# Scattering expert results to token order, with eight row buffers and a transposed first expert layer

## What was changed

The expert results are no longer stored by tile and gathered by token. Each row of `sorted_x` gets two more columns that hold its token number (padding rows hold numbers behind the tokens), and GpSimd scatters each finished tile's rows by these numbers into `y_rows`, which is in token order. The final stage then loads each batch with one plain transfer, all sixteen issued at once into sixteen places. The row loads use eight buffers with a semaphore each instead of two. The first expert layer is computed with the middle units on partitions: VectorE copies the expert's first-layer weights to one of two fixed buffers, and four matmuls take those as stationary operand and the transposed rows as moving operand, so the four transposes and VectorE's copy after the GELU are gone. `sorted_y` is no longer filled with zeros; the zero fill of `sorted_x` now writes 512-byte rows, and a fill of the two extra columns is added. The final stage's loops and more of the expert stage's turns are unrolled.

```diff
+    W = D + 2
-        xf_all = sb("xf_all", [P, B, T])
+        xf_all = sb("xf_all", [P, B, NC, W])
...
-        sorted_x = nc.dram_tensor("sorted_x", [ROWS, D], fp32, kind="Internal").ap()
-        sorted_y = nc.dram_tensor("sorted_y", [ROWS, D], fp32, kind="Internal").ap()
+        sorted_x = nc.dram_tensor("sorted_x", [ROWS, W], fp32, kind="Internal").ap()
+        unused = sb("unused", [P, ROWS // P, W - D], mybir.dt.int32)
+        y_rows = nc.dram_tensor("y_rows", [B * T + ROWS, D], fp32, kind="Internal").ap()
...
-                for table in (sorted_x, sorted_y):
-                    rows = table.rearrange("(p r) d -> p (r d)", p=P)
-                    for k in range(0, ROWS // P * D, len_zeros):
-                        sp.dma_start(rows[:, k:k + len_zeros], zeros).then_inc(s_late, 16)
+                rows = sorted_x.rearrange("(p r) w -> p r w", p=P)
+                for k in range(0, PER_P, BLOCK):
+                    sp.dma_start(rows[:, k:k + BLOCK, 0:D], zeros).then_inc(s_late, 16)
+                sp.dma_start(rows[:, :, D:W], unused[:].bitcast(fp32)).then_inc(s_late, 16)
...
-        x_in = [flat(dA[0])[:, k * D:(k + 1) * D] for k in range(2)]
+        AHEAD = 8
+        x_in = [flat(t)[:, 1024 + k * W:1024 + (k + 1) * W] for t in (dA[0], H[0]) for k in range(AHEAD // 2)]
...
-        hid_t = [flat(H[1])[:, k * HC * P:(k + 1) * HC * P] for k in range(2)]
+        w_up = [flat(H[1])[:, k * HC * P:(k + 1) * HC * P] for k in range(2)]
...
             def _(sp):
...
                     if ahead:
                         first = sp.value_load(first_i[0:1, bass.ds(i + 1, 1)], min_val=0, max_val=ROWS - P)
-                        if up and down:
-                            sp.wait_ge(S["e_turned"], at("e_turned", 0))
-                        sp.dma_start(x_in[1 - q], rows_of(sorted_x, first)).then_inc(s_in[1 - q], 16)
-                    if store:
-                        first = sp.value_load(first_i[0:1, bass.ds(i - 2, 1)], min_val=0, max_val=ROWS - P)
-                        sp.wait_ge(S["e_y"], before_last("e_y"))
-                        sp.dma_start(rows_of(sorted_y, first), y_o[q]).then_inc(s_out[q], 16)
+                        if not isinstance(i, int) or i >= AHEAD - 1:
+                            sp.wait_ge(s_out[1 - q], emptied)
+                        sp.dma_start(x_in[(slot + 1) % AHEAD], rows_of(sorted_x, first)).then_inc(s_in[(slot + 1) % AHEAD], 16)
...
+            def _(pool):
+                def turn(i, q, slot, ahead, up, down, store, fresh):
+                    before_last = counts(pool, i, -2)
+                    if store:
+                        ids = x_in[(slot - 2) % AHEAD][:, D:D + 1].bitcast(mybir.dt.int32)
+                        pool.wait_ge(S["e_y"], before_last("e_y"))
+                        nc.gpsimd.indirect_dma_start(y_rows, bass.IndirectOffsetOnAxis(ap=ids, axis=0), y_o[q], None).then_inc(s_out[q], 16)
...
             def _(dve):
...
                     if ahead:
+                        e = dve.value_load(expert_i[0:1, bass.ds(i + 1, 1)], min_val=0, max_val=E - 1)
+                        if down:
+                            dve.wait_ge(S["e_up"], last("e_up"))
+                        nc.vector.tensor_copy(w_up[1 - q], w1[:, bass.ds(e, 1), :].rearrange("p a h -> p (a h)"))
                         dve.wait_ge(S["e_turned"], at("e_turned"))
                         nc.vector.tensor_copy(x_t[1 - q], pb[:, 0:P]).then_inc(S["e_xt"], 1)
-                    if down:
-                        dve.wait_ge(S["e_ht"], last("e_ht"))
-                        nc.vector.tensor_copy(hid_t[1 - q], turn_bank[1 - q][:]).then_inc(S["e_htc"], 1)
...
             def _(pe):
...
+                    if up:
+                        pe.wait_ge(S["e_xt"], at("e_xt"))
+                        for c in range(HC):
+                            ins = mm(up_bank[q][:, c * P:(c + 1) * P], w_up[q][:, c * P:(c + 1) * P], x_t[q],
+                                     start=True, stop=True)
+                        ins.then_inc(S["e_up"], 1)
                     if down:
                         pe.wait_ge(S["e_gelu"], last("e_gelu"))
                         for c in range(HC):
-                            ins = nc.tensor.transpose(turn_bank[1 - q][:, c * P:(c + 1) * P], hid[1 - q][:, c * P:(c + 1) * P], ident[:])
-                        ins.then_inc(S["e_ht"], 1)
-                    if up:
-                        pe.wait_ge(S["e_xt"], at("e_xt"))
-                        mm(up_bank[q][:], x_t[q], w1[:, bass.ds(e, 1), :].rearrange("p a h -> p (a h)"), start=True, stop=True).then_inc(S["e_up"], 1)
-                    if down:
-                        pe.wait_ge(S["e_htc"], last("e_htc"))
-                        for c in range(HC):
-                            ins = mm(y_bank[1 - q][:, 0:D], hid_t[1 - q][:, c * P:(c + 1) * P], w2[:, bass.ds(e_last, 1), c, :].rearrange("p a d -> p (a d)"),
+                            ins = mm(y_bank[1 - q][:, 0:D], hid[1 - q][:, c * P:(c + 1) * P], w2[:, bass.ds(e_last, 1), c, :].rearrange("p a d -> p (a d)"),
                                      start=c == 0, stop=c == HC - 1)
                         ins.then_inc(S["e_down"], 1)
...
         with nc.Block() as block:
             @block.sync
             def _(sp):
+                for b in range(B):
+                    sp.dma_start(y_tok[b], y_rows[b * T:(b + 1) * T].rearrange("(c p) d -> p c d", p=P)).then_inc(s_back[b], 16)
+                for b in range(B):
+                    at = counts(sp, b)
+                    sp.wait_ge(S["f_out"], at("f_out"))
+                    sp.dma_start(out[b], ot[b % 2]).then_inc(s_store[b % 2], 16)
...
-            @block.gpsimd
-            def _(pool):
-                for b in range(B):
-                    q, at = b % 2, counts(pool, b, -2)
-                    if b >= 2:
-                        pool.wait_ge(s_back[q], b // 2 * 32)
-                    pool.wait_ge(S["f_turned"], at("f_turned"))
-                    for c in range(NC):
-                        nc.gpsimd.indirect_dma_start(y_tok[q][:, c * D:(c + 1) * D], None, sorted_y,
-                                                     bass.IndirectOffsetOnAxis(ap=place[:, b * NC + c:b * NC + c + 1], axis=0)).then_inc(s_back[q], 16)
...
             def _(dve):
+                nc.vector.tensor_copy(gates, mods[:, 5]).then_inc(S["f_gate"], 1)
+                dve.wait_ge(S["f_gate"], 3)
+                for b in range(B):
+                    q, at = b % 2, counts(dve, b)
+                    if b >= 2:
+                        dve.wait_ge(s_store[q], b // 2 * 16)
+                    dve.wait_ge(S["f_turned"], at("f_turned"))
+                    nc.vector.scalar_tensor_tensor(ot[q], ring[q][:, 0:T], gates[:, b:b + 1], x_all[:, b], ALU.mult, ALU.add).then_inc(S["f_out"], 1)
...
             def _(pe):
+                for b in range(B):
+                    q, at = b % 2, counts(pe, b)
+                    if b >= 2:
+                        pe.wait_ge(S["f_out"], at("f_out", -1))
+                    pe.wait_ge(s_back[b], 16)
+                    for c in range(NC):
+                        last = nc.tensor.transpose(ring[q][:, c * P:(c + 1) * P], y_tok[b][:, c], ident[:])
+                    last.then_inc(S["f_turned"], 1)
```

More of the change, by code:

```diff
@@ L213, in adaln_block @@
         late_loads = [(w1[:], io["w1"].rearrange("e d h -> d e h")), (w2[:], io["w2"].rearrange("e (c p) d -> p e c d", p=P))]
[L215 to L218, removed]
+        PER_P = ROWS // P
+        BLOCK = 4 * NC
+        zeros = xf_all[:, B - 4:B, :, 0:D].rearrange("p b c d -> p (b c) d")
+        LATE = 16 * (len(head_loads) + len(late_loads) + PER_P // BLOCK + 1)
+        assert PER_P % BLOCK == 0
         with nc.Block() as block:
@@ L239, in _ @@
                 nc.gpsimd.memset(zeros, 0.0)
+                nc.gpsimd.iota(xf_all[:, :, :, D:W].bitcast(mybir.dt.int32).rearrange("p b c a -> p (b c) a"),
+                               pattern=[[P, C], [0, W - D]], base=0, channel_multiplier=1)
+                nc.gpsimd.iota(unused[:], pattern=[[1, PER_P], [0, W - D]], base=B * T, channel_multiplier=PER_P)
                 nc.gpsimd.memset(w_proj[:], 0.0)
@@ L384, in adaln_block @@
         s_mrow = ctx.enter_context(nc.semaphore("s_mrow"))
-        for name in ("e_turned", "e_xt", "e_up", "e_gelu", "e_ht", "e_htc", "e_down", "e_y",
+        for name in ("e_turned", "e_xt", "e_up", "e_gelu", "e_down", "e_y",
                      "f_turned", "f_gate", "f_out"):
@@ L477, in scatter_tokens @@
             pool.wait_ge(s_pos, group + 1)
-            rows = xf_all[:].rearrange("p b t -> p (b t)")
             for c in range(*GROUPS[group]):
                 nc.gpsimd.indirect_dma_start(sorted_x, bass.IndirectOffsetOnAxis(ap=place[:, c:c + 1], axis=0),
-                                             rows[:, c * D:(c + 1) * D], None).then_inc(s_sort, 16)
+                                             xf_all[:, c // NC, c % NC], None).then_inc(s_sort, 16)
```

(108 more changed lines are left out.)

## The program it belongs to

```python
def _moe_mlp(x, gate_w, gate_b, w1, w2):       # E = 8, D = 128, HID = 512
    xf = x.reshape(b * n, d)
    logits = xf @ gate_w + gate_b
    one_hot = jax.nn.one_hot(jnp.argmax(logits, axis=-1), E, dtype=xf.dtype)
    h = jax.nn.gelu(jnp.einsum('td,edh->teh', xf, w1), approximate=True)
    y = jnp.einsum('teh,ehd->ted', h, w2)
    return jnp.einsum('te,ted->td', one_hot, y).reshape(b, n, d)
...
x = x + gb * _L0_ffn_ref(h, ...)               # gb: one gate per batch and channel
```

## Baseline

| | us |
|---|---|
| time, median of 3 | 1466.76 |
| profiled execution, its own time | 1466.13 |
| span in the profile | 1464.2 |
| busy: TensorE / VectorE / ScalarE / GpSimd | 1110.0 / 1004.2 / 809.0 / 489.0 |
| first row transpose of the expert stage | starts 1273.05 |
| last result copy of the expert stage | ends 1413.87 |
| first gather of the final stage | starts 1416.78 |

### Profiler output for the unedited kernel

The page is one execution under the profiler, slowest core; times in us unless marked ns, Lnnn a source line. Parts: engine busy times, 40 slices in busy tenths (PEclk is TensorE's granted clock), DMA queues, the critical chain, the costliest instruction groups (busy, mean ns, idle before and its releaser), DMA issues. The chain is left out here.

```text
span 1464.2 us, 17650 instructions
## 1 busy us (share of the span) xinstructions
PE 1110.0 (76%) x4972; PEld 550.3 (38%) x4973; DVE 1004.2 (69%) x1387; ACT 809.0 (55%) x1527; POOL 489.0 (33%) x290
## 2 busy tenths in 40 slices
PE   1246777889898888989888888989788575477852
PEld 0122343444444344444434444444333222255531
DVE  2048989889898888989898888989883430322222
ACT  0156665677786777777676767768643233122210
POOL 2025464334343433434343433434330070100026
PEclk8559977889898898989899998989796555599985
DMA  9400000000000000000000000000000010011113
GB/s 313 179 0 1 0 22 16 8 23 1 23 2 20 14 8 22 0 22 0 22 9 13 20 2 22 0 22 4 18 16 8 23 49 3 14 36 39 39 42 94
DMA packets 54642, 42.91 MB, mean 29 GB/s; under 512 B 8258, under 2 KB 48722, under 8 KB 54610
## 3 DMA queue, kind: packets, MB, share of 16 engines
q1 hardware_dynamic: 52562, 38.34, 9.0%
q0 software_dynamic: 2048, 4.20, 1.0%
HBM read 12.23 MB, written 17.30 MB: 20 GB/s over the span
## 5 line engine op out<-in xcount | busy, mean ns | idle before, releaser
L573 POOL TENSOR_TENSOR H<-H,c_s 128x1024 f32<-128x1024 f32 x128 | 317.8, 2499 | 398.3 <-DVE H L845 398.3
L1051 PE MATMUL bank<-H,ident 128*128 128x512 f32 x512 | 282.9, 685 | 12.8 <-POOL H L573 12.5
L845 DVE TENSOR_TENSOR_SCAN H<-dA,H 128x2048 f32<-128x2048 f32 x64 | 285.4, 4460 | 0.2
L642 ACT ACTIVATE dA<-dt_s,zero,a_neg 128x255 f32<-128x255 f32 x512 | 260.2, 588 | 12.6 <-DVE dt_s L974 12.1
L631 ACT ACTIVATE PT<-bank,zero 128x512 f32<-128x512 f32 x256 | 175.1, 684 | 122.5 <-PE bank L1083 120.6
L857 DVE TENSOR_REDUCE mx<-bank 128x2 f32<-128x512 f32 x256 | 175.2, 684 | 73.9 <-PE bank L1070 70.4
L838 DVE TENSOR_TENSOR H<-u_s,bank 128x512 f32<-128x512 f32 x256 | 160.8, 678 | 10.9 <-PE bank L1051 6.6
L1083 PE MATMUL bank<-stack 51*128 51x256 bf16 x512 | 111.1, 302 | 58.9 <-ACT PT L631 45.6
L1051 PEld LDWEIGHTS bank<-H,ident 128*128 128x128 f32 x512 | 105.8, 222 | 121.3 <-issue 99.5
L1070 PE MATMUL bank<-stack 48*128 48x256 bf16 x512 | 108.9, 296 | 35.3 <-DVE mx L857 35.0
L1036 PE MATMUL bank<-bc,pick 96*128 96x256 bf16 x512 | 101.0, 286 | 33.1 <-DVE H L838 26.8
(11 more groups left out here) (217 smaller groups left out, 1539.9 us busy)
## 6 DMA issues: line engine op xcount, KB each, us to landing
stack<-qk_p SPq DMA_DIRECT2D x384, 32.0 KB
sorted_x<-xf_all SPq DMA_DIRECT2D x10, 512.0 KB
sorted_y<-xf_all SPq DMA_DIRECT2D x10, 512.0 KB
dA<-sorted_x SPq DMA_DIRECT2D x40, 64.0 KB, 1.8
sorted_y<-dA SPq DMA_DIRECT2D x40, 64.0 KB, 1.6
x_all<-in_x SPq DMA_DIRECT2D x1, 2048.0 KB
w<-in_w SPq DMA_DIRECT2D x1, 2048.0 KB
out<-y_s SPq DMA_DIRECT2D x16, 128.0 KB, 1.7
```

The lines of the kernel that those rows point to most:

```text
L573: tt(h, h, c.to_broadcast([P, NH, 2, T]), ALU.mult).then_inc(S["hc"], 1)
L642: last = nc.scalar.activation(dA[g % 2][:, j * U + n, 1:T], dt_u[:, j, 1:T], ACT.Exp, bias=zero[:], scale=a_neg[:, j, unit * U + n:unit * ...
L845: nc.vector.tensor_tensor_scan(flat, dA[g % 2][:].rearrange("p z t -> p (z t)"), flat, 0.0, ALU.mult, ALU.add).then_inc(S["scan"], 1)
L1051: last = mm(yb[:], ident[:], Hv[g % 2][:, :, n], start=g == 0 and n == 0, stop=g == NU - 1 and n == U - 1)
```

## On the chip

Change in run time: -4.3%.

The changed kernel takes 1401.01 us (median of 4 runs, 1400.76 to 1402.87) against 1466.09 us (median of 4, 1462.26 to 1467.46): ratio 0.9566, 95% interval 0.9548 to 0.9584. The forecast was 1424 us, in a range of 1408 to 1442.

| stretch, us | before | after | difference |
|---|---|---|---|
| start to the pipeline's first product | 56.8 | 66.1 | +9.3 |
| pipeline, to the first scatter of the late sort | 1206.4 | 1206.8 | +0.4 |
| late sort, to the first row transpose | 9.8 | 9.8 | 0.0 |
| expert stage, to the last result copy | 140.8 | 83.6 | -57.3 |
| to the first gather or plain load of results | 2.9 | 4.9 | +2.0 |

What follows compares the result with a forecast made beforehand. TensorE was taken to set the expert stage and GpSimd's row of gathers the final stage, with nothing long beside them. 1466.8 - 29 (expert stage) - 15 (final stage) + 1.5 gave about 1424 us, range 1408 to 1442.

Steps and rivals of the forecast that it cites:

- the middle transposes: Expert stage, TensorE: transposes of the middle units, 0.62 us a tile, 24.6 us in all, removed by the change.
- nearly all row waits: Expert stage, TensorE: of 35.9 us waiting for row loads, 23 us fall inside the stage; nearly all of these go.
- Its way to the other side: Expert stage: scatters held back by VectorE's copies, over 9 us per tile pair, 4.7 us a tile, 1475 us; slower 0.04.
- what is left is 1.15 + 1.15 + 0.33 = 2.63 us a tile: Expert stage, TensorE: first layer, second layer and row transpose added as one tile's time after the change.
- 7 us of fill and drain: Expert stage: fill and drain take the 40 tiles from 105 us to about 112 us, 29 us less than before.
- The term of 105 us: Expert stage: the tiles at 2.63 us each, before fill and drain.
- credited eight buffers: Expert stage, row loads: with eight row buffers nearly all of the 23 us of row waits inside the stage go.
- Forecast 32 us: Final stage: sixteen plain loads replace 32 gathers; the end takes about 32 us instead of 47, 15 us less.
- forecast 10: Final stage: 10 us in which the loads fill the queue ahead of the first stores.
- 1.35: Final stage: time per block for 14 blocks behind the first stores, 19 us in all.
- "1 us around" a store: Final stage, two output buffers: 1 us around each 1.7 us store, for two blocks.
- the forecast 1 to 2: Late stages: one or two microseconds go back for scatters landing after the last tile and for unrolled code.

## Afterwards

### Why the prediction was right about the side and wrong about the size

**Main cause.** The kernel went from 1466.09 to 1401.01 us mainly because the expert stage went from 140.8 to 83.6 us, and that needed two parts of the change together. With only the new row path (eight buffers, the scatter on GpSimd in place of SyncE's stores, trips of eight turns in place of four) and the first layer in its old form, the stage took 126.8 us; with only the new first layer in the kernel before it took 118.5 us. Alone the parts save 14.0 and 22.3 us, together 57.3: 21 us more than their sum. A tile has to satisfy two chains. One is TensorE's turn: 2.94 us in steady tiles with the transposes and VectorE's copy in its middle, 1.90 us without. The other is the row path: in the kernel before, the load of a tile's rows stands on SyncE behind the store of an earlier result, and with the layer shortened alone it is 3.4 us from the end of that result's copy to the row transpose that waits for it, and 5.8 us for a round of two tiles, 2.9 us each. Shortening one leaves the other in charge. The longer trips are worth some 3 us of the 14.0 by estimate, too little to account for the 21.

The final stage, 47.4 to 27.8 us, gave another 19.6 us. It goes with the plain loads in token order: it took 27.9 us with the new rows and the old layer, and 47.5 us with the new layer alone. A later start took 9.3 us back.

**Right: that both stages gain, and that nothing holds the scatters.** The prediction let the middle transposes and nearly all row waits go; the trace after has no row wait behind the first tiles (13.6 us, of which 12.9 lie ahead of the first). Its way to the other side, scatters held back by VectorE's weight copies, did not come: the scatters take 0.95 to 1.05 us, and TensorE did not wait for them. The weight copies were 0.49 us long on average beside scatters and 0.43 us in the kernel with the new layer but no scatters. The Trainium skill says, on the page SBUF — State Buffer, section SBUF: two separate sides, that GpSimd can't write descriptors while VectorE copies fp32 from SBUF to SBUF in its two-port mode. Copies and scatters that are both longer side by side agree with that, but a long block did not show: the longest copy took 0.67 us, and about 0.1 us a tile came out of slack. The price of that way did not add up either: 4.7 us a tile is 188 us for the stage, 47 more than before, and with 15 us less in the final stage the time is about 1499 us, not 1475.

**Wrong: the tile's floor.** The step that failed is "what is left is 1.15 + 1.15 + 0.33 = 2.63 us a tile". It added the mean busy times of the matmuls of two layers and a row transpose. Those bars overlap: a layer's eight products last 1.06 us as a bar and give way to the next after 0.89. The measured tile is 0.11 + 0.90 + 0.89 = 1.90 us, and 40 times that is 76 us, with 7.6 us of fill, loop ends and drain 83.6. The prediction's 7 us of fill and drain came near that, though some 3 us of the 7.6 are tiles at the ends of the loop's trips, which it did not have. The term of 105 us should have been 76, and this error of 29 us is larger than the miss of the whole, 23 us. The sum could have been tried on the kernel before: 1.15 + 1.08 + 0.62 + 0.33 = 3.18 us a tile and 23 us of row waits make 150 us for a stage that took 140.8. The trace of before held the better number: its second layer's weight loads were busy 39.8 us for the same 320 loads, its row transposes' 5.8 us, so two such layers and the transposes give 85.4 us. Its rows, from 1180 us to the end:

```profile
L1443 PEld LDWEIGHTS bank<-w,H 128*128 128x128 f32 x320 | 39.8, 195 | 32.9 <-issue 32.9
...
L1431 PEld LDWEIGHTS bank<-ident,dA 128*128 128x128 f32 x40 | 5.8, 144 | 45.0 <-DMA dA<-sorted_x 35.4 <-issue 8.0 <-DVE dA L1404 1.7
```

That it came so close is in part luck, for these bars overlap a little too: in the changed kernel the weight loads' groups sum to 86.5 us (40.8 + 39.8 + 3.0 + 2.9) in a stage of 83.6. The Trainium skill says, on the page Perfetto Trace Analysis, section Identifying the Most-Contended Engine, that the busy time of matmuls is a poor measure of how close a kernel is to roofline, because they are pipelined, and that the busy share of weight loads is a good one. This case agrees: weight loads were busy 52% of the stage before and 94% after, matmuls 80% and 96%.

**Wrong: what the rows waited for.** The prediction credited eight buffers. In the changed kernel with its loads held to two tiles ahead the stage stayed at 83.5 us. Depth did not do it; what is left is SyncE without the stores. That kernel also had SyncE's turns written out without a loop, so what the loop costs SyncE is not separated from it. With the stores still on SyncE and the new layer, SyncE waited for results in only 12.5 of 80 us; the rest, about 2.5 us a tile by estimate, is its own turn, longer than TensorE's 1.90. The eight buffers also keep each tile's token numbers until its scatter is done. Fewer buffers were not tried, nor eight with the stores still on SyncE.

**Missed: the start.** The prediction priced nothing ahead of the expert stage; it put the fill at nothing without a reason. But the barrier ahead of the pipeline waits for SyncE to issue the fill, and the fill in 512-byte rows takes SyncE longer, 39.1 against 20.4 us for the same 5 MB, in both kernels behind the last input loads, with 3.5 us for the extra columns; leaving out the second table's fill gives back 12.8. The pipeline started 9.3 us later. With the fill moved behind the barrier it started 31.9 us earlier than in the changed kernel, and the time fell by 32.0 us to 1369.02.

**Close: the final stage.** Forecast 32 us, measured 27.8. The first store lands 11.1 us after the first load (forecast 10), and the fourteen blocks behind take 1.13 us each (2.26 for two), not 1.35: the "1 us around" a store was 0.53, VectorE's 0.49 with a few hundredths. The 2.0 us between the stages were in the range of the forecast 1 to 2.

In sum, the expert stage gave 57.3 us where 29 were forecast, the final stage 19.6 where 15 were, 2.0 us went back between the stages where 1.5 were forecast, and the 9.3 us of the later start were not in the sum; 0.4 us is in the pipeline, which lay between 1201.7 and 1210.0 us in the six traces. By luck the missed start hid a third of the stage's error.

### What to carry to other kernels

Price a dense stream of matmuls by the distance from start to start, or, less exactly, by the busy time of its weight loads; adding the bars of overlapping matmuls put 2.63 us where 1.90 was possible. Try such a sum first on a stage whose time is known. When a stage has two chains of nearly equal length, a part of a change that is tried alone shows only the distance to the other chain: here 14 us for the rows, 22 for the layer, and 57 for both. And a transfer that nobody needs for a thousand microseconds is still on the path when a barrier waits for its issue.

### What the runs showed that was not expected

- The DMA engines moved the fills at 412 GB/s in 4 KB pieces and at 145 GB/s in 512-byte rows at a stride of 520 bytes. Whether the size or the stride makes the difference was not tried.
- With VectorE's copy in the middle of TensorE's turn, time is also lost behind the wait for it: the next row transpose begins 1.35 us after the second layer's start, without the copy 0.89, for the same eight products. That the register loads behind the wait are what fills the gap was not shown.
- The start with the changed fill varied, 63.3, 63.6 and 66.1 us in three traces, as the ten fills held SyncE 36.4, 37.0 and 39.1 us; with the fill of before it was 56.6 and 56.8.
